# An audio tower block (tokenizer, two-way Mamba, mixture of experts): softplus by one function, experts kept channel-major, and a new order of the work

## The edit

Softplus is ScalarE's own function, from a fourth table. Unit 0's B is made in its spread form by TensorE, four jobs copied out by VectorE. An expert pair is two products of 375 columns with the channels on the partitions; the routing weights of clips 0 to 2 go to DRAM and come back spread over the partitions, those of clip 3 are spread by TensorE, and VectorE adds b2 and weighs a pair in one operation. TensorE folds the sums back to token rows. GpSimd adds the pairs of clips 0 and 1, VectorE most of clips 2 and 3. ScalarE copies the results out. After the last scan TensorE's jobs use seven banks. Clip pair 1's convolution, statistics and PReLU stand ahead of the scans, nearly all of the third clip's gating after them, and the tables of all engines and of the DMA queue are new. The extra matmuls that filled TensorE's waits in the tail are gone; those ahead of the scans are kept.

```diff
-BANKS = 3
+BANKS, LATE_BANKS = 3, 7
...
+        ('var', 0), ('var', 1), ('x', 0), ('x', 1), ('x', 2), ('z', 3), ('dt', 1), ('dt', 0), ('brep', 1),
+        ('brep', 3), ('bc', 1), ('brep', 2), ('brep', 0), ('spread', 0), ('du', 0), ('bc', 0), ('spread', 1),
+        ('du', 1)],
...
+    'act': [('conv', 0), ('conv', 1), ('gvar', 0), ('wdt',), ('gvar', 1), ('half wo',), ('cen', 0), ('cen', 1),
+        ('var', 0), ('var', 1), ('x', 1), ('x', 0), ('x', 2), ('z', 3), ('dt', 1), ('dt', 0), ('bc', 1),
+        ('spread', 0), ('bc', 0), ('spread', 1), ('spread', 2), ('bc', 2)],
+    'pool': [],
+    'dve': [('conv', 0), ('conv', 1), ('mean', 0), ('mean', 1), ('prelu', 0), ('un', 0), ('un', 1), ('prelu', 1),
+        ('brep', 1), ('brep', 3), ('du', 0), ('du', 1), ('brep', 2), ('brep', 0)],
...
+        2: [('spread', 3), ('x', 3), ('dt', 2)],
+        3: [('bc', 3), ('z', 1), ('z', 2), ('cen', 2), ('z', 0), ('dt', 3), ('cen', 3)],
...
+        (2, 0): [('rank',)],
+        (6, 0): [('gate', 0)],
+        (7, 2): [('un', 2), ('un', 3)],
+        (10, 3): [('gate', 1)],
+        (15, 0): [('gate', 2)],
+        (17, 1): [('eun', 0), ('gate', 3)],
+        (21, 2): [('gate', 4)],
+        (22, 1): [('eun', 1)],
+        (25, 3): [('gate', 5), ('prod', 0, 0)],
+        (27, 2): [('prod', 0, 2)],
+        (27, 3): [('prod', 0, 1)],
+        (29, 1): [('prod', 0, 3), ('gate', 6)],
+        (30, 2): [('eun', 2)],
+        (31, 0): [('prod', 1, 1)],
+        (31, 1): [('prod', 1, 0)],
+        (32, 0): [('gating', 2), ('prod', 1, 3), ('prod', 1, 2), ('gate', 7), ('eun', 3), ('prod', 2, 2),
+            ('prod', 2, 1), ('prod', 2, 3), ('prod', 2, 0), ('gather', 2, 0), ('gather', 2, 1), ('gating', 3),
+            ('prod', 3, 0), ('prod', 3, 1), ('gather', 3, 0), ('prod', 3, 2), ('gather', 3, 1), ('prod', 3, 3)],
...
-GATING_AT = {0: (68, 85), 1: (93, 111), 2: (121, 150)}
+GATING_AT = {0: (72, 87), 1: (91, 106)}
...
+            def write_weights(n):
+
+                wait_taken(sp, ("trans", n))
+                sp.wait_ge(bc_in[n % 2], 16 * NN * (n // 2 + 1))
+                sp.dma_start(bc_dram[0:EXPERTS, n], weight_t[0:EXPERTS]).then_inc(w_out[n], 16)
+
+            def read_weights(n):
+                sp.wait_ge(w_out[n], 16)
+                if n:
+                    for p in range(EPAIRS):
+                        wait_taken(sp, ("exp", n - 1, p))
+                for i in range(PAIR):
+                    src = bc_dram[i:EXPERTS:PAIR, n].unsqueeze(0)
+                    sp.dma_start(spread_w[CH * i:CH * i + CH], src.to_broadcast([CH, EPAIRS, T])).then_inc(w_in[n], 16)
...
+                elif kind == "trans":
+                    pe.wait_ge(gating, GATING_OPS * (n + 1))
+                    for ch in range(CHUNKS):
+                        m = mm(to[0:EXPERTS, CT * ch:CT * ch + CT], weight[:, ch], w["ident"][0:CT, 0:CT], start=True, stop=True)
+                elif kind == "spr":
+                    wait_taken(pe, ("trans", n))
+                    wait_loaded(pe, "sel_e")
+                    m = mm(to[:, 0:T], w["sel_e"][:, entry[2]], weight_t[:], start=True, stop=True)
...
+                elif kind == "brep":
+                    wait_xs(pe, 0)
+                    wait_loaded(pe, "wbc")
+                    for k in range(NN):
+                        m = mm(to[ND * k:ND * k + ND, 0:T], w["wbc"][:, 0, NN * n + k:NN * n + k + 1].to_broadcast([DIN, ND]),
+                               xs[:, 0], start=True, stop=True)
...
+                    for i in range(PAIR):
+                        e = PAIR * entry[2] + i
+                        wait_taken(pe, ("hid", n, e))
+                        m = mm(to[CH * i:CH * i + CH, 0:T], w["w2"][:, e], hidden[:, e], start=True, stop=True)
...
+            def sum_experts(to, n):
+
+                rows = slice(CH * (n % 2), CH * (n % 2) + CH)
+                wait_loaded(pe, "ident", "fold")
+                last = n >= CLIPS - LAST_CLIPS
+                for ch in range(CHUNKS):
+                    mm(to[0:CT, CH * ch:CH * ch + CH], h[rows, n // 2, ch:T:CHUNKS], w["ident"][rows, rows],
+                       start=(ch == 0), stop=False)
+                for p in (2, 3) if last else (0,):
+                    if p < 3:
+                        pe.wait_ge(gathered, 2 * n + 2)
+                    else:
+                        wait_taken(pe, ("exp", n, p))
                     for ch in range(CHUNKS):
-                        at = (i * CHUNKS + ch) * CH
-                        m = mm(to[0:CT, at:at + CH], hidden[:, PAIR * pair + i, ch:T:CHUNKS], w["w2"][:, PAIR * pair + i],
-                               start=True, stop=True)
+                        m = mm(to[0:CT, CH * ch:CH * ch + CH], prod[:, p, ch:T:CHUNKS], w["fold"][:],
+                               start=False, stop=(p != 2))
...
-                    act.activation(exp_part[:, n % 2], bank(entry)[:, 0:T], ACT.Abs, bias=col("dt_b", n % 2)).then_inc(abs_ready, 1)
-                    if GROUP_OF[n] >= AWAITED:
-                        take(entry, positive_part[:, n % 2], ACT.Relu, bias=col("dt_b", n % 2))
-                elif kind == "softplus":
-                    table(NATURAL)
-
-                    first, count = GROUPS[n]
-                    act.wait_ge(abs_ready, first + count)
-                    at = pieces(n)
-                    act.activation(exp_part[:, at], exp_part[:, at], ACT.Exp, scale=-1.0).then_inc(exp_ready, 1)
-                    act.wait_ge(exp_ready, n + 1)
-                    if n >= AWAITED:
-                        act.activation(series[:, at], exp_part[:, at], ACT.Square, scale=HALF_ROOT).then_inc(hsq_ready, 1)
-                    if first > 1:
-                        act.wait_ge(dl_out, 16 * n)
-                        act.wait_ge(du_ready, n)
-                    act.activation(delta[:, at], exp_part[:, at], ACT.Ln, bias=col("one")).then_inc(log_made, 1)
-                elif kind == "relu":
-                    at = pieces(n)
-                    act.wait_ge(excess_made, n - AWAITED + 1)
-                    act.activation(delta[:, at], delta[:, at], ACT.Relu, bias=col("minus_margin")).then_inc(log_ready, 1)
+                    table(SOFTPLUS)
+                    if n >= RING:
+                        if n == RING:
+                            wait_jobs(act, *[("spread", g) for g in range(DG)])
+                        else:
+                            act.wait_ge(dl_out[n - RING], 16)
+                        wait_du(act, n - RING)
+                    take(entry, delta[:, n % RING], ACT.Softplus, bias=col("dt_b", n % 2))
...
+                elif kind == "spr":
+                    if n:
+                        wait_taken(act, ("exp", n - 1, entry[2]))
+                    take(entry, spread_w[:, entry[2]])
...
+                elif kind == "result":
+                    wait_job(act, ("base", n))
+                    wait(act, stored[n % 2], 16 * (n // 2))
+                    act.activation(result[:, n % 2], bank(("base", n))[0:CT, 0:CHUNKS * CH].rearrange("p (c n) -> p c n", c=CHUNKS),
+                                   ACT.Copy).then_inc(taken(("base", n)), 1)
...
-                elif kind == "delta":
-
-                    at = pieces(n)
-                    v.wait_ge(abs_ready, n + 1)
-                    v.tensor_scalar(positive_part[:, at], bank(("dt", n))[:, 0:T].unsqueeze(1), col("dt_b", n), 0.0, ALU.add, ALU.max)\
-                     .then_inc(taken(("dt", n)), 1)
-                    v.wait_ge(exp_ready, n + 1)
-                    v.tensor_scalar(series[:, at], exp_part[:, at], -0.5, 1.0, ALU.mult, ALU.add).then_inc(half_ready, 1)
-                    v.wait_ge(half_ready, n + 1)
-                    v.tensor_tensor(series[:, at], exp_part[:, at], series[:, at], ALU.mult).then_inc(series_ready, 1)
-                    v.wait_ge(log_made, n + 1)
-                    v.wait_ge(series_ready, n + 1)
-                    v.scalar_tensor_tensor(delta[:, at], delta[:, at], -LOG_MARGIN, series[:, at], ALU.add, ALU.max)\
-                     .then_inc(log_ready, 1)
-                    v.wait_ge(log_ready, n + 1)
-                    v.tensor_tensor(delta[:, at], delta[:, at], positive_part[:, at], ALU.add).then_inc(dl_ready, 1)
+                elif kind == "rank":
+                    wait_loaded(v, "rank")
+                    v.tensor_copy(spare[:, CHUNKS:CHUNKS + EXPERTS], w["rank"][:]).then_inc(rank_placed, 1)
+                elif kind == "brep":
+                    wait_job(v, entry)
+                    v.tensor_copy(bcrep[:, 0, 0, n], bank(entry)[:, 0:T]).then_inc(taken(entry), 1)
...
-                    ins = v.tensor_tensor(prod[:, experts],
-                                          outputs[0:CT, 0:PAIR * CHUNKS * CH].rearrange("p (e c n) -> p e c n", e=PAIR, c=CHUNKS),
-                                          weight[:, n, :, experts].rearrange("p c e -> p e c").unsqueeze(3)
```

(118 more changed lines are left out.)

568 lines of the change are left out of this document (202 added, 366 removed), and 4 rows, old and new, of the table BESIDE.

## The program it belongs to

```python
h = prelu(norm_over_clip(conv5_stride2(x) + b))             # 64 channels, 375 tokens a clip
u = layernorm(h)                                            # then for direction f, b (b: tokens reversed):
x, z = split(u @ in_w.T); x = silu(causal_conv4(x) + conv_b)        # 128 channels
dt, B, C = split(x @ xproj_w.T)                             # 16, 16, 16
delta = softplus(dt @ dt_w.T + dt_b)
state = exp(delta * A) * state + (delta * x) * B            # 128 channels x 16 states, over tokens
y = (sum_n(state * C) + D * x) * silu(z) @ out_w.T
h = h + (y_f + y_b) / 2
u = layernorm(h); p = softmax(u @ gate_w + gate_b); keep the two largest of 8
h = h + sum over experts e of p[e] * (gelu(u @ W1[e] + b1[e]) @ W2[e] + b2[e])
```

## Baseline

| | before |
|---|---|
| measured, 3 runs | 276.35 us median (274.06 to 278.41) |
| profiled execution, slowest core | span 272.1 us (265.4 to 272.1 over the cores); its own device time was not recorded apart from the three above |
| TensorE, VectorE, ScalarE, GpSimd busy | 209.6, 206.6, 160.6, 145.2 us |
| the 64 scans, the 64 products ahead of them | 107.1 and 58.0 us of VectorE |
| table loads of ScalarE | 22, 1283 ns each |
| chain that ended last | TensorE 38%, VectorE 19%, DMA 15%, issue 14%, ScalarE 7% |

### Its profile

How to read it: one execution, slowest core, us unless ns; L and a number is a source line. 1 busy time by engine, 2 the same in 40 slices (tenths; PEclk the granted TensorE clock), 3 DMA queues, 4 the chain that set the end, 5 groups by cost and what they waited for, 6 DMA issues and landing times.

```text
span 272.1 us, 2932 instructions; the slowest of 8 cores (265.4 to 272.1 us)
## 1 busy us (share of the span) xinstructions
PE 209.6 (77%) x864; PEld 123.2 (45%) x864; DVE 206.6 (76%) x286; ACT 160.6 (59%) x287; POOL 145.2 (53%) x66
## 2 busy tenths in 40 slices
PE   0898576461978985696667995997885999999994
PEld 0764142120425422233213635844443957577783
DVE  0536578987999799999999599999999379304232
ACT  2227739639881889779956595672966045152720
POOL 0500000289998759995959977597654096004000
PEclk9999968868697999586597996599999558996895
DMA  6600294880679470189367469038000000000000
GB/s 126 173 0 0 49 220 97 161 228 27 157 140 198 96 132 14 56 179 205 73 126 172 112 123 207 11 81 158 0 4 1 0 0 17 0 0 2 0 14 14
DMA packets 17215, 22.97 MB, mean 84 GB/s; under 512 B 2276, under 2 KB 16208, under 8 KB 17200
## 3 DMA queue, kind: packets, MB, share of 16 engines
q1 hardware_dynamic: 16912, 22.63, 39.1%
q10 hardware_dynamic: 288, 0.16, 0.3%
HBM read 20.48 MB, written 2.30 MB: 84 GB/s over the span
## 4 chain that ended last, share of the span: by engine, by line
PE 38%; DVE 19%; DMA 15%; issue 14%; ACT 7%; POOL 4%; SPq 2%; DVEq 0%; ACTq 0%; POOLq 0%
PE ps_job L524 29%; DVE states L1094 8%; PE ps_b L524 5%; DVE ps_b L1080 5%; DMA delta_scratch<-delta 5%; DMA bcrep<-bc_scratch 4%; PE ps_du L524 4%; ACT dec L869 3%; DMA w_average<-in_average 2%; DMA bc_scratch<-bc 2%; DMA drep<-delta_scratch 2%; ACT L736 1%; POOL states L1173 1%; SPq L490 1%; SPq L478 1%
## 5 line engine op out<-in xcount | busy, mean ns | idle before, releaser
L1173 POOL TENSOR_TENSOR states<-states,bcrep 128x1500 f32<-128x1500 f32 (+1 forms) x32 | 105.7, 3319 | 19.6 <-DVE states L1094 19.6
L1094 DVE TENSOR_TENSOR_SCAN states<-dec,ps_b 128x750 f32<-128x750 f32 x64 | 107.1, 1700 | 3.4 <-ACT dec L814 1.9
L869 ACT ACTIVATE dec<-drep,decay 128x374 f32<-128x374 f32 x112 | 57.7, 593 | 11.5 <-DVE states L1094 6.3
L1080 DVE TENSOR_TENSOR ps_b<-ps_du,bcrep 128x750 f32<-128x750 f32 x64 | 58.0, 934 | 4.7 <-PE ps_du L524 4.4
L524 PE MATMUL ps_du<-du,w_sel_d 128*128 128x375 f32 x64 | 32.8, 615 | 18.2 <-DVE ps_b L1080 13.0
L742 ACT ACTIVATE hidden<-ps_job,w_cols 128x375 f32<-128x375 f32 x32 | 18.2, 574 | 35.1 <-PE ps_job L524 34.7
L524 PE MATMUL ps_job<-eun,w_w 128*128 128x375 f32 x64 | 31.6, 629 | 4.6 <-ACT bc L742 2.0
L524 PE MATMUL ps_job<-w_w,hidden 128*125 128x64 f32 x144 | 27.7, 360 | 7.1 <-DVE x_or_prod L976 4.0
L524 PEld LDWEIGHTS ps_job<-w_w,hidden 128*125 128x125 f32 x144 | 27.9, 282 | 9.4 <-issue 5.8
L736 ACT ACT_TABLE_LOAD x22 | 28.2, 1283 | 3.4 <-DVE states L1094 1.5
L1147 POOL TENSOR_TENSOR series<-exp_part,series 128x750 f32<-128x750 f32 x3 | 5.4, 1806 | 43.1 <-ACT series L798 43.1
(11 more groups left out here) (127 smaller groups left out, 268.1 us busy)
## 6 DMA issues: line engine op xcount, KB each, us to landing
bcrep<-bc_scratch SPq DMA_DIRECT2D x28, 375.0 KB, 7.2
drep<-delta_scratch SPq DMA_DIRECT2D x28, 187.5 KB, 4.5
bcrep<-bc_scratch SPq DMA_DIRECT2D x8, 187.5 KB, 4.9
delta_scratch<-delta SPq DMA_DIRECT2D x3, 375.0 KB, 2.6
x_or_prod<-in_x SPq DMA_DIRECT2D x2, 375.0 KB, 6.2
w_w<-in_w SPq DMA_DIRECT2D x1, 512.0 KB, 5.2
delta_scratch<-delta SPq DMA_DIRECT2D x2, 187.5 KB, 8.5
out<-result SPq DMA_DIRECT2D x4, 93.8 KB
```

The source lines that it names most:

```text
L869: ins = act.activation(dec[:, step % DEC_SLOTS, k * T + 1:k * T + T], drep[:, n % 2, g, seg(r)], ACT.Exp, scale=decay[:, 1, at:at + 1])
L1080: v.tensor_tensor(ps_b[:, part].rearrange("p (a b) -> p a b", b=T), ps_du[:, step % 2, 0:T].unsqueeze(1).to_broadcast([P, NG // 2, T]), bc ...
L1094: v.tensor_tensor_scan(states[:, step % ST_SLOTS].rearrange(flat)[:, part][:, order], dec[:, step % DEC_SLOTS, r + i * half:r + i * half + ...
L1173: g.tensor_tensor(states[:, step % ST_SLOTS, part], states[:, step % ST_SLOTS, part], bcrep[:, n % 2, 1, part], ALU.mult)\
```

## On the chip

Faster: a run takes 5.8% less time than it did.

The kernel takes 258.89 us (258.61 to 259.49, 4 runs) where the kernel before takes 277.38 (274.06 to 278.54). The ratio is 0.942, with an interval of 0.937 to 0.946. The times are medians of all executions, the ratios compare only those in which neither die ran slower than the other, and so they are not the ratios of the medians.

A forecast was written before the change was run, and what follows sets the result against it. The prediction took VectorE to bound the kernel during the 32 scan steps. Start 4, scan work 7, idle time 1.5 and tail 1 made 13.5 us less than 276.35: 263 us, 8 times in 10 between 254 and 273.

The forecast's parts named there:

- The start: Ahead of the scans: first scan at 36 to 38 us instead of 41.38, minus 4 us, through ScalarE's softplus and B avoiding DRAM.
- The scans: From first scan to last: about 7 us less VectorE work plus 1 to 2 us less idle time.
- 7 of VectorE's work: In the scans: VectorE loses a PReLU, small operations, a du, gating, two results and two weighings, about 7 us, counting in full.
- 1.5 of idle time: In the scans: cheaper expert jobs keep TensorE from holding up a step, 1 to 2 us of VectorE's 11.6 us idle.
- the operations that were named for them: In the scans, VectorE: PReLU 1.5 us, du 0.55, 13 gating operations about 0.18, two results 0.36, two weighings 0.56; small operations unpriced.
- The tail: After the scans, TensorE busy: expert pairs become two products, against spreading, folding and gating before the last gate; net minus 1 us.
- The sum of the three: Whole kernel: 4 + 7 + 1.5 + 1 = 13.5 us less than 276.35, or 263.
- The risk named for a slower kernel: First units and before the scan: ScalarE's table switches delay decays, weights through DRAM hold VectorE; 15 to 20 us, kernel 280.

## Afterwards

### Why the prediction was right, and which of its steps was not

**The main cause.** Two stretches were shortened. From the last unit's first scan to the end the kernel before needs 71.5 us and the kernel after 60.9, 10.6 us less, and TensorE is busy for nine tenths of it in both (63.7 and 55.1 us). Unit 0's four scan steps, the first of eight such units, fell from 26.8 to 19.7 us. Between them, units 1 to 6 gave 4.3 us back. The last stretch is the larger gain, and none of the smaller parts makes it. The kernel before with softplus, B by TensorE, pair 1 ahead and the third clip's gating behind the scans together took 272.7 us, and its last stretch 71.1. What remained for it were the experts' channel-major form, the seven banks, the new order and the extra matmuls left out. Unit 0 took 25.9 us in the slowest core of that kernel too, with VectorE busy for 20.2 of them; with the new tables it took 19.7. As no expert job stands in unit 0, these 6 us came with the new order of jobs and transfers. In the trace the last stretch holds 9.9 us of expert products where it held 25.0, against 7.2 us of folding and 3.1 of spreading, and in the last unit VectorE's 6.1 us of waits for TensorE are gone.

**The start** was put at 4 us earlier. It came 1.9 us earlier, 39.5 for 41.4, and 1.1 earlier in the mean of the eight cores. The direction was right and the size was not. The pair's convolution in front cost 0.6 to 1.5 us (pair 0's PReLU finished at 17.9 us and not at 17.3, the normalized input at 24.1 and not at 22.6). Not foreseen were a second table load of 1.28 us at each switch to softplus and TensorE's four B jobs ahead of the copies that the scans wait for; what these cost was not measured apart. The combination still matters: with softplus alone the kernel took 276.0 us against 276.7 for the kernel before, with B by TensorE and unit 1's delta first in the queue too 269.1 against 274.7, and with B back through DRAM (and delta behind it in the queue) the kernel after took 272.1 against 275.3. The prediction had priced this combination by the first scan's start alone. With B back, unit 0 was 4.5 us longer as well, so this part carries more than the start itself.

**The scans** were put at 8.5 us less: 7 of VectorE's work, which "counts in full", and 1.5 of idle time. The stretch from the first scan to the end of the last fell by 13.0 us (189.8 to 176.8), of which 7.0 are work (174.9 to 167.9 us busy) and 6.0 are idle time (14.9 to 8.9). The 7 us of work came out, though the operations that were named for them add up to 6.2. The step that failed is the reasoning behind it: that VectorE bounds every step and each microsecond off it is one off the kernel. Twelve more operations of 6.3 us in all cost the kernel after 1.5 us, and its scans 2.1 to 3.4 us. Ten gating operations (1.8 us) moved out of the scans brought 0, with the rest longer by as much as the scans were shorter. And the idle time was taken at 1 to 2 us where it was 6.0. The waits of 2.47, 1.11, 0.61 and 1.89 us for TensorE stood in the last unit, and the mean over 70 to 230 us hid that VectorE was not the only limit there. With the expert products of clips 0 and 1 in half as many instructions the last unit of the kernel before took 25.4 us in place of 28.1 (means of the cores).

**The tail** was put at 1 us less and measured 0.4 from the end of the last scan on (40.9 to 40.5; the scans before ended at 231.1 us, and it is the product behind them that ended at 232). That split is too fine: last unit and tail are one stretch filled by TensorE, and its saving showed in the part ahead of the last scan.

The sum of the three, 13.5 us, stands against 15.3 on the slowest cores (1.9 + 13.0 + 0.4) and 16 by the ratio. It came this close partly by luck: 2 us too much at the start and 4.5 too little in the scans partly cancel, and inside the scans the 4.3 us that units 1 to 6 gave back set off a part of what the first and the last unit gained.

**The risk named for a slower kernel** was ScalarE's table loads and the weights' way through DRAM. The loads did come, 42 in place of 22, and in the scans no wait of VectorE was ended by ScalarE itself. But the delay that was feared shows at one remove. In the kernel after TensorE waited 2.21 us (up to 60.66) and 1.53 us (up to 123.89) for ScalarE operations that stood behind table loads, and ran on from there without a pause up to VectorE's waits of 1.25 and 1.78 us for it. ScalarE's share of the chain that ended last rose from 7% to 20%. This fits the 4.3 us that units 1 to 6 gave back; no run takes the loads away to show it. In the old order with softplus, B by TensorE and pair 1 ahead, which took 272.6 us, TensorE waited for ScalarE's loads and VectorE 5.7 us for TensorE. The weights held VectorE once, for 1.1 us. The Trainium skill, ScalarE: Activation LUTs, section What ACT_TABLE_LOAD costs, gives about 1283 ns for the load, which the trace's 1283 confirms, and about 2.66 us for a switch with its drain. Here the next function starts 0.01 to 0.02 us behind a load and a load as soon behind the function in front of it, so the measurement decides for 1.3 us a load.

**What stays open.** In the last stretch the experts' form and the order of the jobs were not separated from one another: doubling the expert products of clips 0 and 1 cost 1.6 us in the new order, not clear of noise, and halving their instructions in the old one brought 2.8, 2.6 of it in the last stretch, which gained 9.7 by the whole change (means of the cores). The smaller parts (seven banks, results by ScalarE, 2.1 us of extra matmuls left out) had no run of their own either. The products of clips 2 and 3, which fill the last stretch, no run changed. The granted clock, which the prediction does not price, differs there too, 0.70 in the last unit and 0.83 behind it before, and 1.00 and 0.94 after; a mean of 1.00 is the level of 2.4 GHz throughout, while the others mix it with 1.2 GHz. The hidden layers' products kept TensorE busy for 0.52 us each before (16.7 us for 32) and 0.41 after (11.0 + 3.7 + 1.5 us for 40). At 0.41 those 32 would have needed 3.7 us less, by an estimate from these rows; how much of that is clock they do not tell. The clock alone does not make the gain in the last unit: among the eight cores of the kernel before it took 28.9 us at 0.70, 28.0 to 28.1 at 0.76 and 27.6 to 27.8 at 0.81 and 0.82. Carried on to 1.00 that would be 3 of the 10 us, an estimate from these rows. How the rest of the 10.6 us divides between fewer products and the order, no run here shows. That the order kept TensorE free of the backlog in the last unit is argued from what remains and is not shown.

### What to carry to other kernels

Split the scans, or whatever repeats, by their units before summing: idle time in one unit of eight (6 of 29 us here) names another engine as a limit, and there work taken off the busiest engine can only move the wait: ten operations moved out brought nothing here. Parts that pull on one chain are to be priced together. Here softplus alone was worth nothing that could be measured and with B and the new start of the DMA queue 5.6 us in one order, and taking B away (with its place in the DMA queue) in another cost 12.4. A job moved ahead of a pipeline is no exchange at par: a clip pair's convolution and PReLU ahead of the scans cost 3.6 us in the old order, and moving them back into the scans of the new one cost 7.7 (a part of which was a wait that this edit brought itself).

### What the runs showed of the hardware that was not expected

- A VectorE operation of 375 columns in SBUF stretched from 0.41 to 3.57 us when it started as GpSimd's product of 1500 columns started (46.67 and 46.68 us; GpSimd's ended at 50.03). Beside such products one of a single column took 2.52 us in place of 0.22, and a product of two SBUF tiles 2.30 in place of 0.55. The scans, which read one input from PSUM, kept 1.70 us beside GpSimd. The Trainium skill, GPSIMD Engine Reference, section 1. Specifications, says that the two engines share their SBUF interfaces, with contention for VectorE's two-port modes or two SBUF inputs. The traces agree in that the 375 columns and the product were held; whether the former ran in a two-port mode they do not show.
- Each switch to Softplus shows two table loads, one at the line that asks for it and one at the function's own, back to back (six pairs in the kernel after):

```profile
29.50 1.28 ACT L694 ACT_TABLE_LOAD   x1
30.78 1.28 ACT L700 ACT_TABLE_LOAD   x1
32.08 1.04 ACT L700 ACTIVATE delta<-ps_job,w_cols 128x375 f32<-128x375 f32 x2
```

- A matmul instruction with 128x64 weights and 375 columns took 478 ns in the median in the last stretch after (mean granted clock 0.96), and four of them, two for each half of the output's partitions (a pair of experts), 0.85 us together, where four one behind the other would take 1.9; so the halves overlap. The twelve instructions of a pair took 2.1 us before at the least, at a lower clock (0.83 in the mean behind the scans).
